# Slot networks, first pass: an order of its own for each engine, five fixed PSUM banks, odd tiles normalised on ScalarE

**Trace summary.** One profiled execution on the slowest core, in us unless ns is written; L12 is line 12 of the kernel. 1 busy time (PEld: TensorE's weight loads), 2 busy tenths in 40 slices (PEclk: granted clock), 3 DMA queues, 4 the chain that ended last, 5 costly groups with the idle time before them and its releaser, 6 DMA issues.

```text
span 1985.6 us, 43277 instructions; the slowest of 8 cores (1964.0 to 1985.6 us)
## 1 busy us (share of the span) xinstructions
PE 1640.9 (83%) x14790; PEld 935.2 (47%) x14790; DVE 1338.6 (67%) x2325; ACT 1068.9 (54%) x1707; POOL 844.5 (43%) x748
## 2 busy tenths in 40 slices
PE   5999999999977853378988988889889898867756
PEld 2445545454544432145555555555555555534431
DVE  5465756656537844767777887777777877558737
ACT  0258586675835632067666666666656666535610
POOL 3011111110013302367777877777778777532100
PEclk9999999999978985589999999999999999889965
DMA  9725655544639999310221221122221221269679
GB/s 189 136 65 126 160 132 154 145 124 118 176 102 227 295 244 186 117 44 33 76 86 65 86 86 61 70 75 86 76 82 69 86 77 43 54 204 335 182 272 339
DMA packets 94328, 262.15 MB, mean 132 GB/s; under 512 B 12897, under 2 KB 29282, under 8 KB 93732
## 3 DMA queue, kind: packets, MB, share of 16 engines
q1 hardware_dynamic: 52404, 176.89, 25.8%
q0 software_dynamic: 37104, 65.72, 18.7%
q10 hardware_dynamic: 4608, 16.78, 2.3%
HBM read 232.00 MB, written 80.48 MB: 157 GB/s over the span
## 4 chain that ended last, share of the span: by engine, by line
PE 57%; ACT 13%; DVE 11%; issue 11%; DMA 5%; POOL 1%; DVEq 1%; ACTq 0%; SPq 0%; POOLq 0%
PE bF L2040 7%; PE aF L496 6%; PE aF L537 6%; PE bF L2156 5%; PE aS L569 4%; PE bF L2050 4%; PE aO L552 3%; ACT Wslot L606 3%; PE f_F L1116 2%; PE bF L2026 2%; PE bB L2005 2%; ACT hfeat L2277 2%; PE aF L504 1%; ACT b_res L2314 1%; ACT htok L2234 1%
## 5 line engine op out<-in xcount | busy, mean ns | idle before, releaser
L606 ACT ACTIVATE Wslot<-aS,cvals_s 128x1024 bf16<-128x1024 f32 (+1 forms) x352 | 301.2, 909 | 127.7 <-PE aS L569 127.4
L2428 DVE TENSOR_TENSOR b_m<-bB,b_xx 128x1024 bf16<-128x1024 f32 x128 | 154.4, 1217 | 2.2 <-POOL b_mixc L1953 2.0
L1953 POOL TENSOR_TENSOR xout<-b_m,b_hf 128x1024 bf16<-128x1024 bf16 x64 | 125.2, 1969 | 47.8 <-DVE b_m L2428 47.8
L2277 ACT ACTIVATE hfeat<-bF 128x512 bf16<-128x512 f32 x128 | 76.5, 597 | 125.0 <-PE bF L2040 123.8
L2156 PE MATMUL bF<-Wslot,b_ygT 128*128 128x512 bf16 x512 | 132.3, 405 | 3.4 <-ACT b_ygT L2338 3.4
L569 PE MATMUL aS<-aQf,aKf 64*128 64x512 bf16 (+3 forms) x768 | 118.4, 337 | 18.9 <-ACT Wslot L606 12.3
L2040 PE MATMUL bF<-b_mixc,Wslot 128*128 128x256 bf16 x1024 | 123.8, 275 | 10.5 <-ACT hfeat L2277 5.4
L537 PE MATMUL aF<-Wslot,aOf 128*128 128x512 bf16 x512 | 126.3, 394 | 0.5 <-DVE xout L676 0.3
L1953 POOL TENSOR_TENSOR b_mixc<-b_m,b_hf 128x1024 bf16<-128x1024 bf16 x64 | 124.4, 1966 | 2.0 <-DVE b_m L2428 1.1
L2050 PE MATMUL bF<-Wslot,xout 128*128 128x512 bf16 x512 | 118.4, 379 | 7.6 <-DVE xin L2526 6.5
L2040 PE MATMUL bF<-xout,Wslot 128*128 128x256 bf16 x1024 | 117.0, 272 | 7.2 <-DVE htok L2516 6.5
(11 more groups left out here) (372 smaller groups left out, 3864.1 us busy)
## 6 DMA issues: line engine op xcount, KB each, us to landing
xin<-x1d SPq DMA_DIRECT2D x56, 512.0 KB, 6.5
xin<-x SPq DMA_DIRECT2D x32, 512.0 KB, 5.3
xout<-x SPq DMA_DIRECT2D x32, 512.0 KB, 6.2
x1d<-xout SPq DMA_DIRECT2D x32, 512.0 KB, 3.5
x2d<-xin SPq DMA_DIRECT2D x32, 512.0 KB, 4.7
xin<-x2d SPq DMA_DIRECT2D x32, 512.0 KB, 5.3
x3d<-xin SPq DMA_DIRECT2D x32, 512.0 KB, 2.9
Wslot<-fWihT_h POOLq DMA_DIRECT2D x6, 2048.0 KB, 48.5
```

Of the source, the lines that this page charges most:

```text
L606: e_ex.inc(a.activation(Pk[:, :, qo:512], psS[i % 2][:, :, 0:512 - qo], AF.Exp, bias=cvals[:, 1:2], scale=0.125), s)
L1953: return eng.tensor_tensor(dst, mm[:].rearrange("p (a o q) -> p a o q", a=2, o=2), hf[n % 2][:, 2 * s:2 * s + 2, :].unsqueeze(1).broadcast_to(
L2277: ins = a.activation(dst[:, 2 * o2:2 * o2 + 2, :], bank(tok)[:].rearrange("p (a q) -> p a q", q=256), AF.Identity)
L2428: ins = v.tensor_tensor(m4, src.rearrange("p (a q) -> p a q", a=2), xx[:, 2 * s:2 * s + 2, :].rearrange("p a q -> p (a q)").unsqueeze(1).b ...
```

**Starting point.**

| | us |
|---|---|
| median of 3 executions | 1987.18 (1985.47 to 2110.29) |
| profiled execution, its own time | 1987.17 |
| its span, slowest core | 1985.6 |
| spans of the eight cores | 1964.0 to 1985.6 |
| PE busy | 1640.9 (83%) |
| DVE busy | 1338.6 (67%) |
| ACT busy | 1068.9 (54%) |
| POOL busy | 844.5 (43%) |

**Computes.**

```python
# x: the normalised tokens, (4096, 1024) on each core; 64 slots
ctx = concatenate([x, slot_mean], axis=-1)
h = gelu(ctx @ w1 + b1, approximate=False)            # 512 wide
route_logits = (h @ w2 + b2) / (abs(tau) + 0.1)       # 64 wide
topk_vals, topk_idx = top_k(route_logits, 8)
topk_w = softmax(topk_vals, axis=-1)
alpha = (one_hot(topk_idx, 64) * topk_w[..., None]).sum(axis=-2)
slot_input = einsum('bts,btd->bsd', alpha, x)
denom = alpha.sum(axis=1) + 1e-08
si = slot_input / denom[..., None]
...                          # GRU step, attention among the 64 slots, layer norm
out = einsum('bts,bsd->btd', alpha, slot_values) @ wo + bo
```

**Modification.** Each engine gets its own list `around(b, eng)`, in which the work of several blocks stands side by side. Every kind of PSUM user has a fixed bank out of five (the two of the transposes, the two of the matmul groups and the upper half of `psC`); a user waits for the eviction of the user before it in that bank. LN of the odd tiles from 5 on is a ScalarE activation with scale and bias, for which GpSimd computes the bias `nm` in one more operation. The loads of input tiles have tokens of their own (LX).

```diff
+        def around(b, eng):
+            c = 4 * b
+            return {
+                "pe": [
+                    ("SI", c), ("LT", c + 11), ("SI", c + 1), ("SI", c + 2),
+                    ("LT", c + 12), ("LM", b + 1), ("SI", c + 3), ("AT", b - 3),
+                    ("GM", b + 2, 0), ("LT", c + 13), ("GM", b + 2, 1),
+                    ("GM", b + 2, 2), ("LT", c + 14), ("GM", b + 2, 3),
+                    ("H", b + 2),
+                ],
+                "act": [
+                    ("GM", b - 1, 2), ("GM", b - 1, 3), ("LT", c + 3),
+                    ("LN", c + 5), ("LT", c + 4), ("EX", b - 1), ("GM", b, 0),
+                    ("LT", c + 5), ("LN", c + 7), ("GM", b, 1), ("LT", c + 6),
+                ],
+                "dve": [
+                    ("LS", c + 11), ("LN", c + 10), ("LS", c + 12), ("AT", b - 4),
+                    ("TB", b), ("LS", c + 13), ("LN", c + 12), ("LS", c + 14),
+                    ("H", b + 1), ("TA", b + 1),
+                ],
+                "pool": [
+                    ("LR", c), ("LR", c + 1), ("LR", c + 2), ("LR", c + 3),
+                    ("H", b - 1),
+                ],
+                "sp": [
+                    ("LX", c - 2), ("LX", c - 1), ("LX", c), ("LX", c + 1),
+                    ("H", b - 3),
+                ],
+            }[eng]
...
+        home = {("AT", 0): 3, ("GM", 0): 2, ("GM", 1): 0, ("GM", 2): 4, ("GM",
+                3): 1, ("LM", 0): 1, ("LT", 0): 4, ("LT", 1):
+                1, ("LT", 2): 2, ("LT", 3): 0, ("SI", 0): 0}
+        banks = [psT[0][:], psT[1][:], psF[0][:], psF[1][:], psC[:, 512:1024]]
...
+        def bank_free(eng, tok):
+            u = prior[tok]
+            if u is not None:
+                (d_ if u[0] in ("AT", "H") else a_)[u[0]].wait_ge(eng, u)
...
+                elif k == "LN":                     # ScalarE
+                    g = tok[1]
+                    if g >= 12:
+                        p_["SI"].wait_ge(a, ("SI", g - 12))
+                    g_lr.wait_ge(a, ("LR", g))
+                    a_["LN"].inc(a.activation(
+                        hts[g % 12], ring[(g - 4) % 6], AF.Identity,
+                        bias=nm[:, g % 2:g % 2 + 1], scale=rs[:, g % 2:g % 2 + 1]),
+                        tok)
...
+                    if ("LN", g) in order["act"]:   # GpSimd
+                        e_rs.inc(ins, tok)
+                        e_rs.wait_ge(gp, tok)
+                        ins = gp.tensor_scalar(nm[:, g % 2:g % 2 + 1],
+                                               mv[:, g % 2, 0:1],
+                                               rs[:, g % 2:g % 2 + 1], -1.0,
+                                               ALU.mult, ALU.mult)
```

More of the change, by code:

```diff
@@ L912, in emit_ffn @@
         rs = fsb("rs", (128, 2), F32)
+        nm = fsb("nm", (128, 2), F32)
         mhalf = fsb("mhalf", (128, 1), F32)
@@ L962, in emit_ffn @@
         psE = fsc.enter_context(nc.psum_tensor(f"{tag}E", [128, 512], F32))
[L966 to L1009, removed]
@@ L1010, in emit_ffn @@
-        e_rc = ev("rc", of("TB"))
+        def around(b, eng):
[27 more added lines that the diff above has]
+            }[eng]
@@ new lines, in emit_ffn, with listed @@
+        kinds_of = {"pe": ("GM", "LT", "AT", "SI", "LM", "H"),
+                    "act": ("LT", "GM", "EX", "LN"),
+                    "dve": ("LS", "LN", "TA", "TB", "AT", "H"),
+                    "pool": ("LR", "H"), "sp": ("LX", "H")}
+        def listed(eng):
+            out = []
+            for b in range(-5, NBLK + 5):
+                for t in around(b, eng):
+                    lim = 32 if t[0] in ("LS", "LR", "LN", "LT", "SI", "LX") else NBLK
+                    if t[0] == "H" and not (first and 3 <= t[1] <= 5):
+                        continue
+                    if t[0] in ("LS", "LR", "LN") and t[1] < 4:
+                        continue
+                    if t[0] == "LX" and t[1] < 10:
+                        continue
+                    if 0 <= t[1] < lim:
+                        out.append(t)
+            return out
@@ new lines, in emit_ffn, with of @@
+        order = {e: listed(e) for e in kinds_of}
+        def of(eng, *kinds):
+            return [t for t in order[eng] if t[0] in kinds]
+        p_ = {k: ev("pe_" + k, of("pe", k)) for k in ("GM", "LT", "AT", "SI", "LM", "H")}
+        a_ = {k: ev("act_" + k, of("act", k)) for k in ("GM", "LT", "EX", "LN")}
+        d_ = {k: ev("dve_" + k, of("dve", k)) for k in ("LS", "LN", "TA", "TB", "AT", "H")}
+        g_lr = ev("pool_LR", of("pool", "LR"))
+        e_ve = ev("ve", of("pool", "LR") + ["mid"])
@@ L1011, in emit_ffn @@
+        e_rs = ev("b_rs", [t for t in of("pool", "LR") if ("LN", t[1]) in order["act"]])
+        e_bn = ev("bn", of("dve", "LS"))
+        e_lg = ev("lg", of("dve", "TA"))
+        e_m8 = ev("m8", of("dve", "TA"))
+        e_sm = ev("sm", of("dve", "TB"))
+        e_rc = ev("rc", of("dve", "TB"))
         e_x = [ev(f"x{i}", [g for g in range(8 if first else 6, 32) if (g - 4) % 6 == i],
@@ L1054, in emit_ffn, with bank16, bank32, ln_done @@
         mg = ev("mid_g", ["rs"])
[L1055 to L1058, removed]
+        home = {("AT", 0): 3, ("GM", 0): 2, ("GM", 1): 0, ("GM", 2): 4, ("GM",
+                3): 1, ("LM", 0): 1, ("LT", 0): 4, ("LT", 1):
+                1, ("LT", 2): 2, ("LT", 3): 0, ("SI", 0): 0}
+        banks = [psT[0][:], psT[1][:], psF[0][:], psF[1][:], psC[:, 512:1024]]
+        users = [[] for _ in banks]
+        prior = {}
+        bank_at = {}
+        for tok in of("pe", "GM", "LT", "AT", "H"):
+            k = tok[0]
+            if k == "H":
+                i = home["GM", 0]
+            elif k == "GM":
+                i = home["GM", tok[2]]
+            else:
+                i = home[k, tok[1] % 4 if k == "LT" else 0]
+            prior[tok] = users[i][-1] if users[i] else None
+            users[i].append(tok)
+            bank_at[tok] = i
+        def bank_free(eng, tok):
+            u = prior[tok]
+            if u is not None:
+                (d_ if u[0] in ("AT", "H") else a_)[u[0]].wait_ge(eng, u)
+        def bank16(tok):
+            i = bank_at[tok]
+            return banks[i] if i < 2 else banks[i].bitcast(BF16)
+        def bank32(tok):
+            i = bank_at[tok]
+            return banks[i] if i >= 2 else banks[i].bitcast(F32)
+        def ln_done(eng, g):
+            if ("LN", g) in order["act"]:
+                a_["LN"].wait_ge(eng, ("LN", g))
+            elif g >= 4:
+                d_["LN"].wait_ge(eng, ("LN", g))
         if not first:
@@ L1061, in emit_ffn @@
             p2v = ev("dve_P2", [(t, h) for t in range(32) for h in range(2)])
-        hs_i = {t: i for i, t in enumerate(of("H"))}
+        hs_i = {t: i for i, t in enumerate(of("pe", "H"))}
         def pe(t):
@@ L1071, in tr @@
                 return mm
-            for tok in order:
+            for tok in order["pe"]:
                 k = tok[0]
@@ L1076, in pe @@
                     g = tok[1]
[L1077 to L1086, removed]
+                    bank_free(t, tok)
+                    ln_done(t, g)
+                    p_["LT"].inc(tr(bank16(tok), hts[g % 12], 128), tok)
                 elif k == "AT":
                     b = tok[1]
[L1089 to L1094, removed]
+                    bank_free(t, tok)
                     d_["TB"].wait_ge(t, ("TB", b))
@@ L1098, in pe @@
                             mm = t.transpose(
-                                psT[i % 2][half(h), tt * 128:(tt + 1) * 128],
+                                bank16(tok)[half(h), tt * 128:(tt + 1) * 128],
                                 alpha[:, 4 * b + tt, :], identb[:])
@@ L1115, in pe @@
                     for dc in range(NDC):
-                        mm = t.matmul(psF[i % 2][:], w1a[:, dc, oc * 128:(oc + 1) * 128],
+                        mm = t.matmul(bank32(tok), w1a[:, dc, oc * 128:(oc + 1) * 128],
                                       hfe[b % 2][:, dc, :],
@@ L1158, in pe @@
                         e_0["bh"].wait_ge(t, 0)
-                    ps = psF[i % 2]
+                    ps = bank32(tok)
                     for dc in range(NDC):
@@ L1266, in act @@
         def act(a):
-            for tok in order:
+            for tok in order["act"]:
                 k = tok[0]
@@ L1275, in act @@
                         hfe[(g // 4) % 2][:, :, (g % 4) * 128:(g % 4 + 1) * 128],
-                        psT[tidx[tok] % 2][:].rearrange("p (a q) -> p a q", q=128),
+                        bank16(tok).rearrange("p (a q) -> p a q", q=128),
                         AF.Identity), tok)
@@ L1282, in act @@
                     p_["GM"].wait_ge(a, tok)
-                    a_["GM"].inc(a.activation(Gf[:, oc, :], psF[gidx[tok] % 2][:],
+                    a_["GM"].inc(a.activation(Gf[:, oc, :], bank32(tok),
                                               AF.Gelu, bias=b1p[:, oc:oc + 1]), tok)
+                elif k == "LN":
[7 more added lines that the diff above has]
```

(37 more changed lines are left out.)

**Predicted.** The prediction took the engines' common order, with VectorE nearly full, to bound the first passes' blocks. About 12 us from nine shorter blocks, less about 1 us per pass for late transposes, was netted as 11 us: 1976 us, range 1963 to 1990.

**Effect.** Slower: a run takes 0.62% more time than it did.

| | before | after |
|---|---|---|
| median, us | 1987.78 (4 runs) | 1999.27 (1997.83 to 2000.86, 4 runs) |
| ratio to before | 1 | 1.0062, 95% interval 1.0042 to 1.0082 |
| profiled execution, its own time, us | 1987.17 | 1998.57 |
| its span, slowest core, us | 1985.6 | 1997.0 |
| spans of the eight cores, us | 1964.0 to 1985.6 | 1985.6 to 1997.0 |

What follows compares the result with a forecast made beforehand.

Steps and rivals of the forecast that it cites:

- The middle of a pass is set by the common order with VectorE nearly full: First pass of both slot networks: common engine order sets a block's 13.57 us; changed block estimated at 12.3 us.
- A normalisation on ScalarE costs about 1.0 us: Two of four normalisations per block, 0.81 us each on VectorE, go to ScalarE at about 1.0 us each.
- Nine blocks gain 1.3 us each: First passes: about five blocks of the first network and four of the second each shorten by 1.3 us, about 12 us.
- The blocks ahead of these nine are held by transfers: Earlier blocks of both first passes wait for transfers, one input tile for 14.07 us, and keep their time.
- four blocks of the second network gain: The four blocks at the end of the second network's first pass each gain 1.3 us.
- The four last transposes come one after another: End of each first pass: routing-weight transposes queue behind the slot sums, about 1 us more per pass.
- The strongest way to end slower: Input tiles and ScalarE's longer queue stall each of 16 blocks by about 1 us, giving 2003 us.

**Why the prediction was wrong.**

The forecast was 1976 us, from a shorter block; measured were 1999.27 us, a ratio of 1.0062. The main cause is the order of two kinds of work that the prediction did not follow through the new lists. First, in the first network GpSimd reloads a weight slot after TensorE's step with the hidden weights, and in the new list this reload stands ahead of the reciprocal standard deviation of the very tile that TensorE needs next, without which the tile cannot be normalised. Second, four pairs of transpose and copy of alpha, the routing weights, were left for the end of each pass. With the reload put behind two more tiles' deviations the first network's pass (the mean of eight cores, as all lengths of passes and blocks here unless a core is named) fell by 7.2 us and the ratio to 1.0039; with the transposes put beside their slot sums each pass's end fell by 4.3 us and the ratio to 1.0034; with both the ratio was 0.9996, its interval 0.9982 to 1.0009. So these two account for the loss; why nothing was won is taken up at the end of this part.

Point by point:

- *The middle of a pass is set by the common order with VectorE nearly full, and a block can fall from 13.57 to 12.3 us.* The length came true where nothing else stood in the way: the free blocks took 11.65, 12.10 and 12.54 us on the slowest core. Of the reason the order held, the full VectorE did not: in the kernel before, the seventh block also took 13.57 us, with VectorE busy only 8.72 us. With the odd tiles on VectorE again the ratio rose from 1.0062 to 1.0105 and the two passes grew by 4.5 us; a full and free block, 13.64 us before, was 12.94 us so and 12.17 us with them on ScalarE. The lists and banks thus gave one half of the gain, the moved normalisations the other.
- *A normalisation on ScalarE costs about 1.0 us, by the eviction of equally many elements.* It took 1.24 us. The eviction has neither bias nor scale from memory; the normalisation has both. The Trainium skill, "ScalarE: Activation LUTs", section "What ACT_TABLE_LOAD costs", gives 186 ns plus 0.833 ns for each element and about 93 ns for each such operand, by which 1024 elements with two operands are an estimated 1.22 us; the trace agrees. The error is 0.24 us twice in a block and did not turn the result.
- *Nine blocks gain 1.3 us each, five of them in the first network.* This is the step that failed. Three of these five hold a step with the hidden weights, and they went from 15.5 to between 18.3 and 18.8 us. The sum took the change's deeper order as free of new waits and did not ask, for each engine's list, what an entry waits for and what stands behind it. Behind the wait TensorE also lost its clock. In these blocks of the kernel before, the granted clock was 1.00. On core 5 after the change TensorE stood still for 2.2 us until the late normalisation. In the next group of eight matmuls, at 678.44 us, the granted clock was 0.64 in the mean, so most of it ran at the lower of the two levels, 1.2 and not 2.4 GHz, and the group took 2.92 us where a like group at 708.80 us took 1.83. With the reload moved, the clock in the two blocks measured was 1.00 again.
- *The blocks ahead of these nine are held by transfers and keep their time, and four blocks of the second network gain.* The fourth to seventh block there fell by 1.7 us together, where 5.2 were forecast, and 1.1 us of it is the seventh alone. The blocks in between still waited for tiles, which took 13.0 to 13.9 us to land in the median of a core. Each tile buffer is one of six, so a load can start only when the tile six before has been normalised. On core 3 one buffer was given free at 1819.82 us (the end of the first line) and read again at 1833.68 us, 13.9 us later, after a wait for its load:

```profile
1819.01 0.81 DVE L1385 TENSOR_SCALAR xout<-f_xe,f_mv,f_rs 128x1024 bf16<-128x1024 f32 x1
...
1833.68 0.69 DVE L1376 BATCH_NORM_STATS2 f_bst<-f_xe 128x6 f32<-128x512 f32 x1 [0.68 <-DMA f_xe<-x3d]
```

  A like span in the kernel before is 14.3 us, with no wait. A shorter block thus leaves a load less time than it takes. The run with both moves and the weights spread over every third tile bears this out: on the two cores where a tile landed in 10.8 and 11.1 us, VectorE waited for no tile from 1800 us on and each of the five blocks from the third to the seventh took 12.1 to 12.5 us, while on the core with 14.7 us three of these five took 13.7 to 15.3 us. Why the cores differ is not known. The early blocks did not keep their time either: the second block grew from 22.6 to 24.2 us in the first network and from 16.7 to 20.2 us in the second. In the first network it is not a tile that holds it. GpSimd stands still for 11 to 15 us ahead of one weight load, before as after, with a tile's deviation behind it; the profile does not show what for.
- *The four last transposes come one after another, about 1 us more per pass.* The mechanism was right, the term mis-sized: the ends grew by 5.0 us in the first network and by 3.6 us in the second. A pair takes 1.42 us, and taking three of the four away gave 4.3 us in each pass. The sum also took this term once for two passes: 12 less 2 is 10 and not 11 us.
- *The strongest way to end slower: tiles and ScalarE's longer queue stall each block, 2003 us.* The time came near, but the reason held only in part. ScalarE's queue was not it: without any normalisation on ScalarE the kernel was slower still. In the second network tiles held the second block, which grew by 3.4 us, but not each block by 1 us: that pass won 0.9 us ahead of its end.

The gain that was to be had is missing even with both moves, and no run took its causes away one by one. The traces say where it went. In the first network the kernel with both moves wins 1.7, 1.5 and 1.5 us in its first, third and seventh block, against the kernel before. It loses 3.2 us ahead of its first matmul group, 2.5 us in its second block, 1.1 us in the three blocks with a hidden step, and 0.8 us at its end. In the second network it wins 4.3 us from the third to the seventh block, 0.7 us ahead of the second and 0.7 us at its end, and loses 4.3 us in the second block. (Two runs of the old order differ by 0.9 us in the first network's second block.) The 3.2 us are the first fault once more, and all kernels with the new lists have them: TensorE's list puts the transpose of the fifth tile ahead of the first matmul group, and this tile's deviation stands in GpSimd's list behind four loads for the hidden step, which themselves wait for a store. On core 3 after the change:

```profile
587.99 1.01 PE L1127 MATMUL f_C<-identb_s,f_htok 128*128 128x128 bf16 x8 [6.82 <-DVE f_htok L1385]
588.80 3.62 PE L1157 MATMUL f_F<-hfeat,Wslot 128*128 128x512 bf16 x8
```

Before, the first group did not wait for that tile: it began 6.3 us after the first transpose, now 9.6 us after it. In the blocks with a hidden step the next block waits for VectorE's copy of that step out of a shared bank (15.8 us a block with the reload moved, 15.5 in the old order); moving that copy was not tried, nor were the lists without the five banks.

**What to carry to other kernels.**

When engines get orders of their own, read each list for entries that wait on a late event, a reload behind a matmul group above all, and ask what in the same list stands behind them: an engine that is busy 5 us of 18 can hold the whole block. Work that is pushed back by several blocks to be out of the way comes back as a queue at the end of the loop, and work that is drawn forward can stand ahead of the first matmuls; write the first and last iterations out before you trust the middle. And a faster middle shortens the time that each buffer's load has, so look at the landing time beside the time from a buffer's release to its next use.

**What the runs showed of the hardware.**

- An activation of 128x1024 from SBUF (float32) with a bias and a scale per partition took 1.24 us, and one from PSUM (bfloat16) with neither 1.02 us.
- A wait of TensorE inside an otherwise full block cost more than its length: after one of 2.2 us the granted clock was 0.64 in the next group of eight matmuls, which took 1.1 us longer than one at full clock.
- With weights and tiles in flight together an input tile of 512 KB landed in 13.0 to 13.9 us in the median of a core in the second network of the changed kernel (before the change 11 to 12 us). In the attention layer between the networks, from 850 us on, loads of the same size landed in 3.2 to 7.3 us on core 5. The Trainium skill, "DMA: Bandwidth & Descriptors", section "Queues, rings and completion order", says that each DMA engine goes round between the queues that have work; that tiles take longer beside the weights agrees with it.
